# Windowed-attention stack: V loaded into TensorE, softmax weights divided on GpSimd, the norm's affine on ScalarE, and a new order of work

**Profile.** One profiled execution on the slowest core, in us unless ns is written; L12 is line 12 of the kernel. 1 busy time (PEld: TensorE's weight loads), 2 busy tenths in 40 slices (PEclk: granted clock), 3 DMA queues, 4 the chain that ended last, 5 costly groups with the idle time before them and its releaser, 6 DMA issues.

```text
span 4279.7 us, 169117 instructions
## 1 busy us (share of the span) xinstructions
PE 3987.9 (93%) x65073; PEld 2784.4 (65%) x65073; DVE 3378.8 (79%) x6465; ACT 2963.1 (69%) x6765; POOL 2335.9 (55%) x3577
## 2 busy tenths in 40 slices
PE   6999999999999996787789999999999999879998
PEld 3677777777777774555467777777777777645554
DVE  6888888888888885666578888888888888745554
ACT  4777777777777774455467777777777777626653
POOL 5777777777777772000267777777777777500000
PEclk9999999999999998999899999999999999979999
DMA  2111111111111110000011111112111121100000
GB/s 68 36 49 40 33 51 34 50 39 34 50 35 49 40 33 28 0 0 0 10 42 30 51 38 47 42 30 53 36 48 41 30 54 34 32 1 0 0 0 10
DMA packets 122195, 138.81 MB, mean 32 GB/s; under 512 B 44156, under 2 KB 66552, under 8 KB 121976
## 3 DMA queue, kind: packets, MB, share of 16 engines
q1 hardware_dynamic: 122104, 137.59, 12.6%
HBM read 35.76 MB, written 1.05 MB: 9 GB/s over the span
## 4 chain that ended last, share of the span: by engine, by line
PE 83%; issue 12%; DVE 2%; ACT 1%; POOL 1%; DVEq 0%; DMA 0%; ACTq 0%; POOLq 0%; SPq 0%
PE QB L545 24%; PE TB L551 17%; PE OB L616 8%; PE SB L590 6%; PE OB L605 6%; PE OB L640 6%; PE OB L659 3%; PE OB L751 3%; PE SB L762 2%; PE QB L740 1%; PE OB L635 1%; PE TB L740 1%; PE TB L623 1%; PE OB L629 1%; PE QB L725 0%
## 5 line engine op out<-in xcount | busy, mean ns | idle before, releaser
L407 POOL TENSOR_TENSOR t<-t 128x512 f32<-128x512 f32 x768 | 979.2, 1276 | 504.1 <-DVE t L1154 504.1
L545 PE MATMUL QB<-wqkv,xst 128*128 128x512 f32 x2304 | 1182.6, 610 | 28.7 <-DVE t L1154 17.9
L431 POOL TENSOR_TENSOR t<-t,rn 128x1024 f32<-128x1024 f32 x384 | 738.7, 1924 | 30.0
L901 ACT ACTIVATE sq<-QB 128x512 f32<-128x512 f32 x768 | 444.5, 592 | 222.1 <-PE QB L545 168.9
L1151 DVE TENSOR_TENSOR t<-QB,rot 128x512 f32<-128x512 f32 x768 | 513.5, 669 | 33.9 <-ACT sq L901 33.3
L1154 DVE TENSOR_TENSOR t<-QB,rot 128x512 f32<-128x512 f32 x768 | 522.1, 680 | 7.9 <-POOL t L407 7.8
L1162 DVE TENSOR_REDUCE ss<-sq 128x8 f32<-128x512 f32 x768 | 511.2, 676 | 2.8
L545 PEld LDWEIGHTS QB<-wqkv,xst 128*128 128x128 f32 x2304 | 386.4, 191 | 182.6 <-issue 106.9
L551 PE MATMUL TB<-ident,t 128*128 128x128 f32 x3072 | 415.4, 278 | 4.5 <-POOL t L431 2.9
L551 PEld LDWEIGHTS TB<-ident,t 128*128 128x128 f32 x3072 | 334.6, 141 | 111.4 <-issue 84.0
L929 ACT ACTIVATE pT<-TB 128x512 f32<-128x512 f32 x384 | 208.6, 595 | 233.2 <-PE TB L551 233.2
(11 more groups left out here) (187 smaller groups left out, 7493.7 us busy)
## 6 DMA issues: line engine op xcount, KB each, us to landing
vj<-xs SPq DMA_DIRECT2D x1536, 64.0 KB, 2.0
wqkv<-L_ffn_Wqkv SPq DMA_DIRECT2D x36, 512.0 KB, 3.6
wo<-L_ffn_Wo SPq DMA_DIRECT2D x12, 512.0 KB, 4.2
w<-L_ffn_W SPq DMA_DIRECT2D x12, 341.0 KB, 3.0
w<-L_ffn_W SPq DMA_DIRECT2D x12, 128.0 KB
xs<-L_attn_x SPq DMA_DIRECT2D x8, 128.0 KB, 3.7
tabs<-rotary SPq DMA_DIRECT2D x1, 1024.0 KB, 7.1
out<-xs SPq DMA_DIRECT2D x8, 128.0 KB, 2.5
```

The costliest lines, as they stand in the source:

```text
L407: gp.tensor_tensor(t1[:, g, c, :], t1[:, g, c, :], t2[:, c % 2, :], ALU.add).then_inc(S[f"add{c}"], 1)
L431: gp.tensor_tensor(t, t, r1.unsqueeze(2).to_broadcast([P, 16, DH]), ALU.mult).then_inc(S["kn" if k else "qn"], 1)
L545: pe.matmul(QB[c % 2][:, :], xst[:, g, :], wqkv[:, BATCH * c:BATCH * c + BATCH], start=True, stop=True).then_inc(S[f"qk{c}"], 1)
L901: act.activation(sq[:, c % 2, :], QB[c % 2][:, :], ACT.Square).then_inc(S[f"sq{c}"], 1)
```

**Old kernel.**

| | before |
|---|---|
| time, median of three | 4278.81 us |
| profiled execution: its time, its span | 4281.46 us, 4279.7 us |
| mean granted TensorE clock | 0.976 |
| busy share: TensorE (PE), VectorE (DVE), ScalarE (ACT), GpSimd (POOL) | 93%, 79%, 69%, 55% |
| the chain of work that ended last, by engine | PE 83%, issue 12%, DVE 2% |
| the chain, by line | projections L545 24%, transposes L551 17%, values L605 6%, scores L590 6% |

**Computes.**

```python
def attn_layer(x, Wqkv, qs, ksc, Wo):
    b, n, _ = x.shape
    qkv = x @ Wqkv
    q, k, v = jnp.split(qkv, 3, -1)
    sh = lambda t: t.reshape(b, n, HEADS, DIM_HEAD).transpose(0, 2, 1, 3)
    q, k, v = (sh(q), sh(k), sh(v))
    q = l2norm(q) * qs
    k = l2norm(k) * ksc
    ...
    q = q * cos * scale + rotate_half(q) * sin * scale
    inv = 1.0 / scale
    k = k * cos * inv + rotate_half(k) * sin * inv
    out = local_attention(q, k, v)   # own window of 32 and the one before
    out = out.transpose(0, 2, 1, 3).reshape(b, n, INNER)
    return out @ Wo

def ffn_layer(x, g, bln, W1, b1, W2, b2):
    mu = x.mean(-1, keepdims=True)
    var = ((x - mu) ** 2).mean(-1, keepdims=True)
    xn = (x - mu) / jnp.sqrt(var + 1e-05) * g + bln
    hg = xn @ W1 + b1
    a, gate = jnp.split(hg, 2, -1)
    return a * jax.nn.gelu(gate, approximate=False) @ W2 + b2

# the stack: DEPTH 6, HEADS 16, DIM_HEAD 64, WINDOW 32, x (8, 256, 128)
for i in range(DEPTH):
    x = attn_layer(shift_tokens(x), Wqkv[i], q_scale[i], k_scale[i], Wo[i]) + x
    x = ffn_layer(shift_tokens(x), ln_g[i], ln_b[i], W1[i], b1[i], W2[i], b2[i]) + x
...
# the whole kernel
x = x + 0.5 * _L0_ffn_ref(_layernorm(x, axis=-1), ...)
x = x + _L0_attn_ref(_layernorm(x, axis=-1), ...)
x = x + 0.5 * _L0_ffn_ref(_layernorm(x, axis=-1), ...)
x = x + 0.5 * _L1_ffn_ref(_layernorm(x, axis=-1), ...)
x = x + _L1_attn_ref(_layernorm(x, axis=-1), ...)
x = x + 0.5 * _L1_ffn_ref(_layernorm(x, axis=-1), ...)
```

**Modification.** The product with V swaps its operands: the 64x64 block of V is the loaded side and 32 columns of pT the moving side, so the result comes out transposed, with the head's features on the partitions, and ScalarE copies it from OB straight to oT. The transposes of o, and the buffer osb's use in them, are gone. In every odd pair of heads the two heads land in swapped halves of the partitions, and the rows of Wo are loaded in that order (three transfers a layer). Since the result now has no token on its partitions, the weights are divided by their sums ahead of their transposes, in two halves on GpSimd, and VectorE's division of the result goes. The norm's multiply and add with its two vectors moves from VectorE to ScalarE. The list of work of every engine is put in a new order, with one more step of lead for a few pieces.

```diff
+            def divide(n, g):
+
+                gp.wait_ge(S["rec"], upto(n))
+                for k in range(2):
+                    t = pr[:, g, 4 * k:4 * k + 4, :, :]
+                    gp.tensor_tensor(t, t, rs[:, g, 8 * k:8 * k + 8].rearrange("p (m a) -> p m a", a=2).unsqueeze(3).to_broadcast([P, 4, 2, DH]),
+                                     ALU.mult).then_inc(S["div"], 1)
...
                 def step(B, b, has):
                     W, T = numbers(p, B)
                     if has(1):
-                        add(T(0, 1), 0, 0)
-                        add(T(0, 1), 0, 3)
-                        guard(T(0, 1), 0, 0)
-                        add(T(0, 1), 0, 2)
-                        guard(T(0, 1), 0, 1)
-                        normalise(T(0, 1), 0, 0)
-                        normalise(T(0, 1), 0, 1)
-                        add(T(1, 1), 1, 0)
-                        add(T(1, 1), 1, 1)
-                        guard(T(1, 1), 1, 0)
                         add(T(1, 1), 1, 2)
-                        add(T(1, 1), 1, 3)
+                        normalise(T(1, 1), 1, 0)
                         guard(T(1, 1), 1, 1)
                     if has(3):
                         root(W(3))
                     if has(1):
-                        normalise(T(1, 1), 1, 0)
+                        divide(T(0, 1), 0)
                         normalise(T(1, 1), 1, 1)
                     if has(0):
                         add(T(0, 0), 0, 1)
+                        guard(T(0, 0), 0, 0)
+                        add(T(0, 0), 0, 0)
+                        add(T(0, 0), 0, 2)
                     if has(-1):
                         tables(W(-1), window(b, -1), layer(p, b, -1))
+                    if has(0):
+                        normalise(T(0, 0), 0, 0)
+                        add(T(0, 0), 0, 3)
+                        guard(T(0, 0), 0, 1)
+                    if has(1):
+                        divide(T(1, 1), 1)
+                    if has(0):
+                        normalise(T(0, 0), 0, 1)
+                        add(T(1, 0), 1, 1)
+                        add(T(1, 0), 1, 0)
+                        add(T(1, 0), 1, 3)
+                        guard(T(1, 0), 1, 0)
...
-            def p_transposes(n, g, before, centred=None):
-                pe.wait_ge(S["exp"], upto(n, 2))
-                for k in range(2):
-                    if k == 1 and centred is not None:
-                        pe.wait_ge(S["cen"], upto(centred))
-                    else:
-                        pe.wait_ge(S["evo"], upto(before, 2, k + 1))
-                    four(k, lambda m: pr[:, g, m, :, :].rearrange("p a b -> p (a b)"), "trp")
-
-            def o_transposes(n, g, before):
-                pe.wait_ge(S["osb"], upto(n, 2))
-                for k in range(2):
-                    pe.wait_ge(S["evk"], upto(before, 2, k + 1))
-                    four(k, lambda m: osb[:, m, :, :].rearrange("p a b -> p (a b)"), "tro")
...
+            def p_transposes(n, g, k):
+                pe.wait_ge(S["div"], upto(n, 2, k + 1))
+                four(k, lambda m: pr[:, g, m, :, :].rearrange("p a b -> p (a b)"), "trp")
...
-                for m in range(PAIRS):
+                for i in range(PAIRS // 2):
                     for j in range(QUADS):
-                        for a in range(2):
-                            r = slice(64 * a, 64 * a + 64)
-                            last = pe.matmul(OB[a][32 * j:32 * j + 32, DH * m:DH * m + DH],
-                                             pT[r, m, 32 * j:32 * j + 32], vj[r, g, j, DH * m:DH * m + DH],
-                                             start=True, stop=True, skip_group_check=True)
+                        for e in range(2):
+                            m = 2 * i + e
+                            for a in range(2):
+                                r = slice(64 * a, 64 * a + 64)
+                                d = slice(64 * (a ^ e), 64 * (a ^ e) + 64)
+                                last = pe.matmul(OB[e][d, P * i + 32 * j:P * i + 32 * j + 32],
+                                                 vj[r, g, j, DH * m:DH * m + DH], pT[r, m, 32 * j:32 * j + 32],
+                                                 start=True, stop=True, skip_group_check=True)
                 last.then_inc(S["pv"], 1)
 
-            def output(u, before, lay):
-
-                pe.wait_ge(S["wo_ld"], lay * 16 + 16)
-                pe.wait_ge(S["osb"], upto(before, 2, 1))
+            def output(u, lay):
+
+                pe.wait_ge(S["wo_ld"], lay * 48 + 48)
                 pe.wait_ge(S["evo"], upto(u * 2 + 1, 2))
...
-            def gates(u, before, lay):
+            def gates(u, lay):
                 pe.wait_ge(S["w1_ld"], lay * 16 + 16)
-                pe.wait_ge(S["osb"], upto(before, 2))
...
+                        pe.wait_ge(S["evo"], upto(T(1, 2), 2, 1))
+                        output(W(2), layer(p, b, 2))
+                    if has(0):
+                        if has(1):
+                            pe.wait_ge(S["vev4"], upto(T(1, 1)))
+                        elif has(1):
+                            pe.wait_ge(S["rot2"], upto(T(1, 1), 2))
+                        elif has(1):
+                            pe.wait_ge(S["rot0"], upto(T(1, 1), 2))
+                        elif has(1):
+                            pe.wait_ge(S["vev4"], upto(T(0, 1)))
+                        elif has(1):
+                            pe.wait_ge(S["rot2"], upto(T(0, 1), 2))
+                        else:
+                            pe.wait_ge(S["rot0"], upto(T(0, 1), 2))
+                        project(T(0, 0), 0, 0, None)
+                    if has(1):
+                        pe.wait_ge(S["evk"], upto(T(0, 1), 2, 1))
+                        p_transposes(T(0, 1), 0, 0)
+                        pe.wait_ge(S["evk"], upto(T(0, 1), 2))
+                        p_transposes(T(0, 1), 0, 1)
                     if has(3):
-                        if not has(2):
+                        if has(2):
+                            pe.wait_ge(S["evo"], upto(T(1, 2), 2))
+                        else:
+                            pe.wait_ge(S["ve"], upto(W(3)))
+                        widen(W(3))
+                    if has(1):
+                        pe.wait_ge(S["evp"], upto(T(0, 1), 2, 1))
+                        q_transposes(T(1, 1), 1, 0)
+                        pe.wait_ge(S["evp"], upto(T(0, 1), 2))
+                        q_transposes(T(1, 1), 1, 1)
+                    if has(0):
+                        pe.wait_ge(S["rot0"], upto(T(0, 0), 2))
+                        project(T(0, 0), 0, 2, layer(p, b, 0))
+                    if has(1):
+                        pe.wait_ge(S["evq"], upto(T(1, 1), 2, 1))
+                        k_transposes(T(1, 1), 1, 0)
+                        pe.wait_ge(S["evq"], upto(T(1, 1), 2))
+                        k_transposes(T(1, 1), 1, 1)
...
+                        values(T(0, 1), 0, W(1))
...
+                        gates(W(3), layer(p, b, 3))
+                    if has(1):
+                        scores(T(1, 1), 1)
+                    if has(0):
+                        pe.wait_ge(S["rot3"], upto(T(0, 0), 2))
+                        project(T(0, 0), 0, 5, layer(p, b, 0))
+                    if has(3):
+                        pe.wait_ge(S["gelu"], upto(W(3), 3))
+                        ups(W(3))
...
             def take_o(n, g, u):
                 act.wait_ge(S["out"], upto(u - 1))
+                act.wait_ge(S["pv"], upto(n))
                 for k in range(2):
-                    act.wait_ge(S["tro"], upto(n, 2, k + 1))
-                    act.activation(oT[:, 4 * k:4 * k + 4, g, :], TB[k][:, :].rearrange("p (m q) -> p m q", m=4), ACT.Copy).then_inc(S["evo"], 1)
+                    act.activation(oT[:, :, g, :].rearrange("p (i e) q -> p i e q", e=2)[:, :, k, :], OB[k][:, :].rearrange("p (i q) -> p i q", q=P),
+                                   ACT.Copy).then_inc(S["evo"], 1)
...
+            def affine(u, lay):
+                act.wait_ge(S["lng_ld"], lay * 32 + 32)
+                act.wait_ge(S["scale"], upto(u))
+                act.activation(cenw, cenw, ACT.Identity, scale=lnp[:, 0:1], bias=lnp[:, 1:2]).then_inc(S["affine"], 1)
...
-            def divide(n, g):
-                dve.wait_ge(S["rec"], upto(n))
-                dve.wait_ge(S["tro"], upto(n - 1, 2))
-                dve.wait_ge(S["pv"], upto(n))
-                for k in range(2):
-                    dve.tensor_tensor(osb[:, :, k, :], OB[k][:, :].rearrange("p (h d) -> p h d", d=DH),
-                                      rs[:, g, :].rearrange("p (m a) -> p m a", a=2)[:, :, k].unsqueeze(2).to_broadcast([P, 8, DH]),
-                                      ALU.mult).then_inc(S["osb"], 1)
...
-            def scaled(u, lay):
+            def scaled(u):
                 dve.wait_ge(S["bc"], upto(u))
                 dve.tensor_tensor(cenw, cenw, OB[1][:, 0:2 * P], ALU.mult).then_inc(S["scale"], 1)
```

(102 more changed lines are left out.)

285 lines of the change are left out of this document (151 added, 134 removed).

**Outcome.** Change in run time: +2.9%.

The kernel after took 4401.03 us (median of four) beside 4278.43 us for the kernel before in the same session: 1.0289 times as long, 95% interval 1.0271 to 1.0307. The forecast was 4159 us, with a range of 4095 to 4290.

A forecast was written before the change was run, and what follows sets the result against it. TensorE was taken to bound the kernel at 33.33 us a step; 1.89 us saved by removed transposes less 0.64 for the dearer product gives 1.25 us, times 96 steps 120 us, hence 4159 us, range 4095 to 4290.

The forecast's parts named there:

- the price of the product: Product with V on TensorE: four 64x64 tiles at 14 ns a record, 1.74 us instead of 1.42, 0.64 us more a step.
- the bad case: Product with V: only two of four tiles overlap, 27 ns a record, 3.5 us, about 4490 us; chance of slower overall 0.19.
- The removed transposes: Both transposes of o on TensorE go: 1.02 and 0.87 us, 1.89 us a step off the bounding engine.
- the one wait of 0.47 us: TensorE's wait ahead of the gates: taken as staying, with one projection to fill the gap while ScalarE copies the product.
- a lesser risk: Longer road sum, division, transpose, product: waits in the new order of about 1 us a step would leave little gain.
- The division ahead of the transposes: GpSimd gains four multiplies of 0.96 us, 3.9 a step, 27.9 us in all, so only TensorE reaches 28 us.

**Why the prediction was wrong.**

**The main cause.** What made the kernel slower is the swapped product with V (V loaded, the weights moving). With that alone put into the kernel before, the time rose from 4276 to 4387 us, 1.0256 times, 111 us; with that alone turned back in the kernel after, it fell from 4401 to 4287 us, which is 1.0032 times the kernel before. The product took 2.00 us instead of 1.42, twice a step of 33.3 us in which TensorE was idle for only half a microsecond, so 1.2 us x 96 steps = 115 us went straight to the end. The rest of the change, which was to pay for it, came out at nothing.

The forecast of 4159 us was 242 us too low. In the steady state a step took 34.23 us against 33.33 - 1.25 = 32.08 forecast, 2.15 us more, which is 185 us over 86 steps. Of these 2.15 us, 0.56 are the price of the product, 1.06 are waits, and 0.53 are TensorE's own work taking longer. The remaining 57 us lie in filling and draining the pipeline: they took 45 us more than before, and the forecast had counted a saving of 12 us there.

**The price of the product was mis-sized.** The prediction took half of a 128-column transpose, 0.054 us, over four tiles at once, 14 ns a record and 1.74 us a product, 0.64 us more a step. It was 2.00 us, 15.6 ns a record, and 1.2 us more a step. The difference, 0.56 us a step, is 54 us in all. The direction was right, and so was the limit set for the bad case: 27 ns a record never came. A half of the array's rows writing the same PSUM bank as the other was named as the thing that might make it dear; giving each half a bank of its own left the product at 2.00 us. In the trace the mean load went from 105 to 135 ns as its columns went from 32 to 64, with the moving side halved, and the total still rose, so halving the moving side did not pay for doubling the loaded one. Whether the wider loads or the fewer tiles at once did it was not separated. The Trainium skill, "TensorE: Matmul & The Clock Gate", section "LDWEIGHTS (loading the stationary operand)", gives a load as columns / 1.2 ns, whatever the rows; 27 ns for 32 columns more is an estimate by that page, and this trace shows 30. For the whole load the page's formula gives an estimate of 27 and 53 ns, and here the trace decides: 105 and 135.

**The removed transposes were not worth their length.** The prediction took 1.02 + 0.87 = 1.89 us a step off TensorE. As work that was right, as time it was not. In the old order, with V loaded and VectorE's division kept, leaving the transposes out gave 1.30 us a step and 116 us in all, not 181. 0.37 us of the missing 0.59 came back where a projection now waited for the copies of o and v on ScalarE, a wait that had lain behind the transposes. 0.19 us came back where two projections now stood directly behind the scores: they took 1.91 us instead of 1.72, as the transposes there had taken 1.02 us where eight took 0.87 elsewhere. What the transposes did, besides their work, was to fill TensorE's time while other engines freed its banks.

**The waits of the new order were the step that failed.** The prediction let the one wait of 0.47 us stand and took no other into the sum; waits of about 1 us it held for a lesser risk. In the kernel after TensorE's idle time rose from 0.48 to 1.54 us a step: 0.57 ahead of the gates until ScalarE has copied the product out, 0.84 ahead of group 1's projections until the exponential and the copies of v are done, 0.13 between the transposes of the weights. So the step is 33.33 - 1.89 + 1.20 + 1.06 = 33.70 us by these terms, and 34.23 was measured. The 0.53 us between are about what slower starts make: 0.24 for the two projections behind the second wait (1.96 us, not 1.72), 0.19 for the half of the transposes behind the third (0.63, not 0.44), and the 0.15 us of the removed transposes that stayed.

Filling the wait ahead of the gates with the scores only moved it to the up matmuls, behind the GELU, with the same 4401 us. Filling the other too, with the copies of v put ahead of the exponential, laid bare the road exponential, sum, reciprocal, division, 4.7 us on three engines, and the kernel took 4579 us; about half of that loss is TensorE's clock, which fell in six steps of ten. So the waits are not single flaws in the list: each of the two orders that filled one met another behind it. That the removed transposes had been the cover, as they stood right behind the scores in the kernel before, is argued from the rows; no run put equal work back in their place.

**The division ahead of the transposes.** GpSimd took 1.04 us for each half, as forecast (0.96), and with 28 us of work a step it did not become the bound. Without the division the kernel took 4358 us, 43 us less, but TensorE's two larger waits stayed; what went is the wait of 0.13 us and the slow start behind it. So it is a smaller part. From the kernel before with V loaded and the transposes of o left out (0.9985 times before) to the kernel after (1.0289 times) there are 3.0%, 130 us, for division, affine and new order together; some 43 of them go with the division. The other 87 us were not split further: what the affine on ScalarE costs by itself was not tried.

**Filling and draining were left out.** The forecast multiplied one step by 96. The joins that end the feed-forward, one a step, show the rest; these are rows of the timeline, of the kernel before (L1243) and of after (L1387), at the end of the first pass.

```profile
1623.16 0.48 DVE L1243 SCALAR_TENSOR_TENSOR Y<-OB,lnp,Y 128x256 f32<-128x256 f32 x1 [0.51 <-PE OB L659]
...
1694.69 0.48 DVE L1243 SCALAR_TENSOR_TENSOR Y<-OB,lnp,Y 128x256 f32<-128x256 f32 x1 [1.79 <-PE OB L659]
```

```profile
1670.79 0.47 DVE L1387 SCALAR_TENSOR_TENSOR Y<-OB,lnp,Y 128x256 f32<-128x256 f32 x1
1712.79 0.48 DVE L1387 SCALAR_TENSOR_TENSOR Y<-OB,lnp,Y 128x256 f32<-128x256 f32 x1 [4.47 <-PE OB L654]
...
1756.14 0.48 DVE L1387 SCALAR_TENSOR_TENSOR Y<-OB,lnp,Y 128x256 f32<-128x256 f32 x1 [3.15 <-PE OB L654]
```

The first and last row of each fence lie three steps apart: 71.5 us before and 85.4 after. Over both passes, fillings included, this is some 45 us of the 122; the steady steps are the other 77 (0.90 us x 86). Most of it is not the product's: with the old product turned back in, the steady steps are 0.2 us shorter than before, 17 us over 86, and the kernel is still 14 us longer (1.0032 times), so filling and draining take some 30 us there. A likely reason is that the neighbour windows' work has run out and covers the roads through other engines no longer: the step of 42.0 us from the first row to the second took 35.7 without the division.

**What to carry to other kernels.**

Price both sides of a matmul before swapping its operands: with 64-row tiles in f32, 64 loaded and 32 moving columns took 2.00 us where 32 loaded and 64 moving took 1.42 for the same product. Before counting removed work as time saved, look at what it covered: for each wait on another engine, add up the bounding engine's work between the producer and the consumer, and compare it with the road through the others. Then move the work in the order of one wait alone and look which wait comes behind it. And count the first and last steps of a software pipeline by themselves, since a longer road costs most where nothing covers it.

**What the runs showed of the hardware.**

**TensorE's clock fell after waits of about two microseconds, in some steps and not in others.** In the kernel with the scores ahead of the gates, a projection ahead of the up matmuls and the copies of v ahead of the exponential, busy time by window (us, then engines, and the granted clock third from the end):

```profile
1022.00:1029.00 7.00, 4.93 (x18) 2.54 (x16) 4.88 (x10) 6.10 (x12) 4.91 (x5) 1.00 0.19 47
1029.00:1033.00 4.00, 3.62 (x13) 2.84 (x12) 3.48 (x6) 1.19 (x2) 3.69 (x7) 0.58 0.20 49
1102.00:1107.00 5.00, 4.35 (x27) 3.44 (x28) 4.61 (x9) 2.51 (x6) 4.69 (x8) 1.00 0.21 52
```

After a stretch in which TensorE was busy for 4.93 us of 7, the granted clock was 0.58 of full speed for 4 us, mostly the lower level of 1.2 GHz, and then full again. The six down matmuls took 2.56 us there instead of 1.30. The third row is the same place two steps on: TensorE had waited as long before it, 0.33, 1.74 and 0.37 us, and the clock stayed at 1.00. Of ten steps in a row the clock fell in six; these took 36.85 to 36.89 us and the others 35.17 or 35.18, so one fall cost 1.7 us. In the kernel after, with its shorter waits, the clock was 1.00 all through the steady steps of the first pass.

**A small copy on VectorE waited for GpSimd.** In the kernel after, a copy of 8 elements a partition took 1.25 us (timeline, start us, us):

```profile
1001.09 1.36 POOL L412 TENSOR_TENSOR t<-t 128x512 f32<-128x512 f32 x1
1001.23 1.25 DVE L1353 COPY cen<-Y 64x8 f32 x1
```

It ended at 1002.48, GpSimd's addition at 1002.45. In the kernel before the same copy had a median of 292 ns, in the kernel after one of 1250. The multiplication that makes the norm's diagonal went from a median of 415 ns to 928; it ran while GpSimd divided the weights. The kernel after without that division bears this out: the multiplication took 415 ns again, and the copy, which now came just ahead of GpSimd's addition, 170 ns (medians). The Trainium skill, "GPSIMD Engine Reference", section "1. Specifications", says that the SBUF interfaces are shared with VectorE, with contention for VectorE's instructions with two SBUF inputs or in a two-port mode; the multiplication has two SBUF inputs and agrees, at 928 ns beside the division and 415 without it. The copy has one input, and the trace doesn't show in which mode it ran. VectorE is not the bounding engine; together the two took 1.5 us more of its time a step.
